# Layer 1's key stores issued late in the experts stage, the ones beside the values set there by GpSimd, and the combination's first rows loaded in two transfers

### What does this kernel compute?

```python
# layer 0, experts: the two best of 8 for each token
h = gelu(_ln(einsum('td,edh->teh', xf, w1) + b1, ln1_g, ln1_b))
y = einsum('teh,ehd->ted', h, w2) + b2
out = einsum('ted,te->td', y, combine)          # combine: two gates a token
x = x + _ln(out + xf, ln_g, ln_b)
# layer 1, cross attention (16 heads of 16 features)
q = (_layernorm(x) @ wq.T)...                   # needs the result above
k = (ctx @ wk.T)...                             # needs the context only
v = (ctx @ wv.T)...
out = softmax(q @ k.T * SCALE) @ v
```

### What was edited?

SyncE now issues the six key stores behind the load of the last tile (39), where it issued them before behind the loads of tiles 0 and 1. The memset that writes ones beside layer 1's values goes from `route0`'s GpSimd stream (ahead of its last eight scatters) to the start of GpSimd's stream in `experts0`. The first four token tiles of the combination (1 MB) come in two transfers of two tiles, on a semaphore each, and VectorE waits for the second half only at tile 2.

```diff
--- before.py
+++ after.py
@@ -1485,7 +1485,7 @@
     Q = 4
     GROUPS = NT // Q
     x_loaded = [sem(f"x_loaded4_{q}") for q in range(GROUPS)]
-    ctx_loaded, more_loaded, ones_set = sem("ctx1_loaded"), sem("more1_loaded"), sem("v1_ones")
+    ctx_loaded, more_loaded = sem("ctx1_loaded"), sem("more1_loaded")
     k_done, k_hi_ready, k_lo_ready = sem("k1_done"), sem("k1_hi_ready"), sem("k1_lo_ready")
     OUT, TURN, POS, COLS = 0, 3, 6, 7
     K_BANKS = (0, 1, 2, 3, 4, 5, COLS, POS)
@@ -1535,9 +1535,6 @@
 
             def send(q):
 
-                if q == GROUPS - 1:
-                    pool.wait_ge(out_done, NT)
-                    nc.gpsimd.memset(kv1.vS[:, :, :, DK1:], 1.0).then_inc(ones_set, 1)
                 pool.wait_ge(slot_ready, q + 1)
                 for t in range(q * Q, (q + 1) * Q):
                     for j in range(2):
@@ -1774,7 +1771,7 @@
         for i in range(N - 3, N + 1):
             partial(i)
 
-    dest_ready, to_ready = sem("dest_ready5"), sem("to_ready5")
+    dest_ready, to_ready, ones_set = sem("dest_ready5"), sem("to_ready5"), sem("v1_ones")
 
     def counted(i, b):
 
@@ -1792,10 +1789,6 @@
 
             load(0, 0)
             load(1, 1)
-            for m in range(KD):
-                heads = slice(m * H // KD, (m + 1) * H // KD)
-                for i, part in enumerate((kv1.hi, kv1.hi, kv1.lo)):
-                    sp.dma_start(d.k1[heads, i * DK1:(i + 1) * DK1, :], part[:, m, :]).then_inc(kv1.k_stored, DMA)
 
             def step(i, q, exists):
                 if exists(i + 2) and exists(i + 4):
@@ -1811,7 +1804,12 @@
             with sp.Fori(0, (N - 6) // 2) as j:
                 step(2 * j + 1, 1, lambda tile: True)
                 step(2 * j + 2, 0, lambda tile: True)
-            for i in range(N - 5, N + 2):
+            partial(N - 5)
+            for m in range(KD):
+                heads = slice(m * H // KD, (m + 1) * H // KD)
+                for i, part in enumerate((kv1.hi, kv1.hi, kv1.lo)):
+                    sp.dma_start(d.k1[heads, i * DK1:(i + 1) * DK1, :], part[:, m, :]).then_inc(kv1.k_stored, DMA)
+            for i in range(N - 4, N + 2):
                 partial(i)
             sp.wait_ge(kv1.k_stored, KD * 3 * DMA)
 
@@ -1828,6 +1826,7 @@
                     nc.gpsimd.indirect_dma_start(d.ybuf0.rearrange("t (j e) -> (t j) e", j=2), bass.IndirectOffsetOnAxis(ap=to[1 - q][:], axis=0), outs[1 - q][:], None,
                                                  bounds_check=2 * S - 1, oob_is_err=False).then_inc(stored[1 - q], DMA)
 
+            nc.gpsimd.memset(kv1.vS[:, :, :, DK1:], 1.0).then_inc(ones_set, 1)
             steps(pool, step)
             for b in range(2):
                 pool.wait_ge(stored[b], N // 2 * DMA)
@@ -1961,7 +1960,7 @@
     UNITS = [(m, ch) for ch in range(NC) for m in range(KD)]
 
     got_loaded = [sem(f"got6_loaded{q}") for q in range(GROUPS)]
-    filled, step6 = sem("filled6"), sem("step6")
+    first_loaded, filled, step6 = sem("got6_first_loaded"), sem("filled6"), sem("step6")
     var_ready, rstd_ready = [sem(f"var_ready6_{i}") for i in range(2)], [sem(f"rstd_ready6_{i}") for i in range(2)]
     lifted, lift_ready = sem("lifted6"), sem("lift_ready6")
     xn_ready, xn_last, xT_done, xT_ready = sem("xn_ready6"), sem("xn_last6"), sem("xT_done6"), sem("xT_ready6")
@@ -1975,8 +1974,8 @@
     with nc.Block() as block:
         @block.sync
         def _(sp):
-            for q in range(GROUPS):
-                sp.dma_start(got[:, tiles(q), :], tokens(d.ybuf0)[:, tiles(q), :]).then_inc(got_loaded[q], DMA)
+            for q, ts in [(0, slice(0, Q // 2)), (0, slice(Q // 2, Q))] + [(q, tiles(q)) for q in range(1, GROUPS)]:
+                sp.dma_start(got[:, ts, :], tokens(d.ybuf0)[:, ts, :]).then_inc(first_loaded if ts.start == 0 else got_loaded[q], DMA)
 
             for u, (m, ch) in enumerate(UNITS):
                 heads = slice(m * H // KD, (m + 1) * H // KD)
@@ -2055,8 +2054,13 @@
             for q in range(GROUPS):
                 st(V.tensor_tensor(x[:, tiles(q), :], x[:, tiles(q), :], kv1.shift.unsqueeze(1).broadcast_to([P, Q, D]), ALU.add))
             for q in range(GROUPS):
-                dve.wait_ge(got_loaded[q], DMA)
-                each(q, lambda t: V.scalar_tensor_tensor(got[:, t, 0:D], got[:, t, 0:D], wgt[:, 0, t:t + 1], y[:, t, 0:D], ALU.mult, ALU.add))
+                for t in range(q * Q, (q + 1) * Q):
+                    if t == 0:
+                        dve.wait_ge(first_loaded, DMA)
+                    if t % Q == 0 and t or t == Q // 2:
+                        dve.wait_ge(got_loaded[q], DMA)
+                    st(V.scalar_tensor_tensor(got[:, t, 0:D], got[:, t, 0:D], wgt[:, 0, t:t + 1], y[:, t, 0:D], ALU.mult, ALU.add))
+                st.wait()
                 each(q, lambda t: V.scalar_tensor_tensor(got[:, t, 0:D], got[:, t, D:2 * D], wgt[:, 1, t:t + 1], got[:, t, 0:D], ALU.mult, ALU.add))
                 moments(0, q, got)
                 each(q, lambda t: V.scalar_tensor_tensor(got[:, t, 0:D], got[:, t, 0:D], mv[0][:, t, 0:1], kv1.gain, ALU.subtract, ALU.mult))
```

### Where does the old version spend its time?

How to read it: one execution, slowest core, us unless ns; L and a number is a source line. 1 busy time by engine, 2 the same in 40 slices (tenths; PEclk the granted TensorE clock), 3 DMA queues, 4 the chain that set the end, 5 groups by cost and what they waited for, 6 DMA issues and landing times. The chain is left out here.

```text
span 1671.5 us, 30334 instructions
## 1 busy us (share of the span) xinstructions
PE 1470.2 (88%) x9954; PEld 723.3 (43%) x9957; DVE 1133.7 (68%) x2659; ACT 913.9 (55%) x1909; POOL 451.0 (27%) x404
## 2 busy tenths in 40 slices
PE   7886999999979829999664999999999999739998
PEld 3433444444438516666430233333333334527776
DVE  8715777777735637766687999999999993611111
ACT  4553777777730103333230799999999997312221
POOL 6532666656621523333312000000000000221111
PEclk9987999999989859999875899999999999859999
DMA  6445222226327431121212010000000100523441
GB/s 217 137 145 161 87 87 88 87 87 202 92 90 265 135 105 51 55 60 47 101 61 49 14 26 14 15 25 14 22 18 14 26 2 2 196 86 125 134 143 47
DMA packets 102490, 139.18 MB, mean 83 GB/s; under 512 B 16064, under 2 KB 80199, under 8 KB 101967
## 3 DMA queue, kind: packets, MB, share of 16 engines
q1 hardware_dynamic: 95950, 123.58, 23.5%
q0 software_dynamic: 6400, 13.83, 2.5%
HBM read 81.42 MB, written 60.47 MB: 85 GB/s over the span
## 5 line engine op out<-in xcount | busy, mean ns | idle before, releaser
L2296 ACT ACTIVATE prob<-psum 128x512 f32<-128x512 f32 (+1 forms) x832 | 445.8, 595 | 93.9 <-PE psum L2420 82.2
L2334 DVE TENSOR_REDUCE mx<-psum 128x2 f32<-128x802 f32 x512 | 470.3, 987 | 21.4 <-PE psum L2404 20.4
L2434 PE MATMUL psum<-prob,big 128*32 128x256 f32 (+1 forms) x3328 | 266.3, 392 | 4.6 <-ACT accs L2290 4.6
L908 POOL TENSOR_SCALAR attention_room<-attention_room 128x416 f32<-128x416 f32 x128 | 200.2, 1564 | 172.8 <-DVE attention_room L942 172.7
L2404 PE MATMUL psum<-k,q 48*128 48x401 f16 x1024 | 183.9, 355 | 30.6 <-DVE mx L2334 15.5
L951 DVE CUSTOM_DVE_ANT_0 mask_area<-psum,mask_area 128x416 f32<-128x416 f32 x256 | 140.6, 587 | 51.7 <-PE psum L991 51.7
L918 ACT ACTIVATE attention_room<-mask_area,attention_room 128x416 f32<-128x416 f32 x256 | 162.1, 636 | 22.2 <-DVE attention_room L951 22.2
L2420 PE MATMUL psum<-q,k 49*128 49x512 f16 (+1 forms) x832 | 167.1, 387 | 0.0
L2377 POOL TENSOR_TENSOR rstd<-var,mhalf 128x1 f32<-128x1 f32 x8 | 5.1, 637 | 526.0 <-DVE var L1438 526.0
L976 PE MATMUL psum<-mask_area,attention_room 128*64 128x512 f32 (+1 forms) x512 | 137.4, 616 | 1.0 <-DVE big L936 1.0
L927 ACT COPY mask_area<-psum 128x512 f32<-128x512 f32 (+1 forms) x128 | 95.5, 746 | 68.5 <-PE psum L1008 61.9
(11 more groups left out here) (282 smaller groups left out, 2101.6 us busy)
## 6 DMA issues: line engine op xcount, KB each, us to landing
xbuf_d<-zeros SPq DMA_DIRECT2D x8, 2064.0 KB, 10.9
big<-in_w SPq DMA_DIRECT2D x16, 1024.0 KB, 9.2
w<-in_w SPq DMA_DIRECT2D x2, 4096.0 KB, 23.6
xbuf_d<-zeros SPq DMA_DIRECT2D x1, 6168.0 KB, 29.3
rows<-xbuf_d SPq DMA_DIRECT2D x8, 771.0 KB, 4.7
rows<-xbuf_d SPq DMA_DIRECT2D x40, 129.0 KB, 2.1
k<-k_d SPq DMA_DIRECT2D x32, 150.1 KB, 3.2
qh_d<-high SPq DMA_DIRECT2D x32, 128.0 KB, 1.8
```

The lines of the kernel that those rows point to most:

```text
L908: nc.gpsimd.tensor_scalar(prob[u % TLAG][:, 0, :], prob[u % TLAG][:, 0, :], recip[:, u % TLAG, 0:1], None, ALU.mult).then_inc(pool_scaled, 1)
L2296: nc.scalar.activation(prob[0:n_keys, i % NP, :], psum[0:n_keys, SCORE + i % SCORE_PLACES, :], ACT.Exp, scale=DK1 ** -0.5).then_inc(exp_do ...
L2334: V.tensor_reduce(out, psum[:, place(n):place(n) + G0, 0:MAX_BLOCK], AX.X, ALU.max).then_inc(max_free, 1)
L2434: mm = T.matmul(psum[s * VW:(s + 1) * VW, ACC, cols], vS[0:n_keys, t, h * VW:(h + 1) * VW], prob[0:n_keys, (n * SUB + s) % NP, cols], star ...
```

### How long did it take before?

| | before |
|---|---|
| median of 3 runs | 1677.26 us (1673.54 to 1678.39) |
| the profiled execution: its time / its span | 1673.22 us / 1671.5 us |
| TensorE busy in the span | 1470.2 us, 88% |
| VectorE / ScalarE / GpSimd busy | 1133.7 / 913.9 / 451.0 us |
| experts of layer 0, first row load to last scatter issued | 604.8 to 810.5 us of the span |
| combination, its first issue | 815.4 us of the span |
| mean granted clock of TensorE | 0.931 of full speed |

### Did it help?

Run time went down by 0.64%.

| | before | after |
|---|---|---|
| median of 4 runs each | 1676.38 us (1673.54 to 1678.39) | 1663.76 us (1659.86 to 1667.68) |
| ratio, 95% interval | | 0.9936 (0.992 to 0.9952) |
| the profiled execution: time / span | 1673.22 / 1671.5 us | 1667.68 / 1665.9 us |
| mean granted clock | 0.931 | 0.935 |

The change makes the kernel 0.64% faster, 10.7 us by the ratio (1676.38 x 0.0064), with 8 to 13.4 us as its 95% interval. The two medians alone differ by 12.6 us, which lies inside it too.

What follows compares the result with a forecast made beforehand. The prediction took the experts' start as bound by row loads and later tiles as paced by compute; 9.0 + 0.8 - 0.5 = 9.3 us gained gave 1668 us, range 1662.5 to 1673.

Steps and rivals of the forecast that it cites:

- The main cause: At the experts' start, six key stores delay tile 2's load; without them TensorE's 8.69 us wait for it should go.
- the start: Start of the experts' pipeline: up to 9.2 us sooner, 8.7 if TensorE's clock stays low; 9.0 in the sum.
- the end: Last scatters of the experts: late stores share the DMA engines with them, costing 0 to 2 us; 0.5 in the sum.
- the memset's term: GpSimd: the memset moves between idle stretches, worth nothing.
- The end of the stores: Behind the last load: stores start at about 787.5 and end near 804.5, ahead of the last scatter at 809.49.
- the strongest way to a slower kernel: Late stores crowd last scatters and code fetch, ending some 14 us after 809.49; about 1680 us; slower by over 0.3%: 0.03.
- The combination's two transfers: Start of the combination: two of VectorE's four 0.42 us operations move into its 2.45 us wait, about 0.8 us.

### Why was the prediction right, and where it was wrong?

It forecast 1668 us (1662.5 to 1673) and faster; the kernel took 1663.76 us, ratio 0.9936 (0.992 to 0.9952), so 10.7 us against 9.3 by its sum. The main cause of the gain is that six stores of layer 1's keys no longer hold up the experts' row loads: that start is 11.2 us shorter. The time lay in the range, but the start and the end were mis-sized and the memset's term was wrong: 2.2 us more won at the start than the 9.0 of the sum, 4.25 us more lost at the end than its 0.5, and 2.7 us won where it had nothing. That these three nearly cancel is luck.

**The main cause was seen.** In the kernel before, six key stores stood in SyncE's queue between the row loads of tiles 0 and 1 and those of tile 2 and on. Their issue occupied SyncE for 8.2 us and the row load behind them landed 6.6 us after its issue, where the median of 40 is 2.1, so TensorE stood idle for 8.69 us until it came. With the stores behind the last row load, the first hidden rows are turned 11.1 us after the first row load instead of 22.3, and the last row load goes out 171.1 us after the first instead of 182.3: the 11.2 us won at the start are kept through 38 tiles, since compute paces those. With the stores' move alone, in the kernel before, the kernel took 1668.4 us, ratio 0.9961 (0.9949 to 0.9974), 6.5 us of the gain. The Trainium skill, page "DMA: Bandwidth & Descriptors", section "Queues, rings and completion order", says that a DMA engine consumes the descriptors of one queue in ring order. By that rule the load behind the stores comes after their data, and the 6.6 us agree.

**The start was sized 2 us too small.** The prediction counted 8.7 to 9.2 us: TensorE's wait for tile 2's rows, and the work that TensorE does behind it before it turns the first hidden rows. It took the start of the first w1 products as fixed. But they began 6.0 us after the first row load before (610.81 - 604.82) and 4.0 us after it in the changed kernel (607.00 - 602.99). TensorE's line of before shows what stood there:

```profile
608.09 0.69 PE L1903 MATMUL psum<-ident,rows 128*128 128x128 f32 x2 [0.26 <-DMA rows<-xbuf_d]
610.81 3.78 PE L1911 MATMUL psum<-w,rowsT 128*128 x4 [2.04 <-issue]
```

2.04 us idle on "issue", a wait for nothing that the profile shows, while the stores moved, just where TensorE reads the tile's expert into a register. SyncE shows the like: 2.03 us between its last store (to 614.56) and the next row load (616.59), where it reads the tile's row. These reads were not moved by themselves, so at the start their part is argued from where they stand.

**The cost at the end was sized wrong: 0.5 us forecast, 4.75 measured.** The prediction allowed 0 to 2 us for the late stores sharing the DMA engines with the last scatters, and nothing else. The scatters were slowed, one to 7.0 us from issue to landing where before none took over 3.0, but VectorE waits for a scatter only two tiles later, and its waits there do not show them. The cost stood where the engines read a tile's expert from on-chip memory into a register, now under the burst of stores: VectorE idle 1.95 us where it was idle about 0.85 elsewhere, TensorE 1.43 us ahead of the w2 products where it was idle 0.30 or not at all, and then those products at a low clock. Two windows of the changed kernel show that (window and its length, then busy us and count of TensorE, its weight loads, VectorE, ScalarE, GpSimd; granted clock, DMA share, GB/s):

```profile
775.00:780.00 5.00, 3.59 (x15) 1.90 (x13) 2.26 (x8) 1.23 (x4) 1.27 (x2) 1.00 0.52 141
780.00:785.00 5.00, 3.97 (x11) 3.11 (x12) 1.88 (x6) 1.28 (x4) 0.89 (x2) 0.66 0.56 203
```

The pieces, each against what it is elsewhere, add up to 1.1 + 1.1 + 1.7 = 3.9 of the 4.75 us; the rest was not taken apart. With the six stores spread over the middle of the stage the end took 22.4 us again and the row loads 1.4 us more, so most of the cost comes neither with the bytes nor with the engines' leaving their loops. It comes with a burst at the end; the burst and the place were not separated. With TensorE's and VectorE's second read of a step moved ahead of the wait that it stood behind, the gap on TensorE and the fall of the clock were gone and VectorE's gap had moved along with its read (0.60 and 1.10 us). That shows the reads as the place of the gaps. It did not take the cost away: the end took 24.4 us, and 1.2 to 2 of the 2.7 us won there are, by estimate, the step that this edit made some 0.4 us shorter throughout. Why a read is slow while the stores move was not measured.

**The end of the stores was forecast right.** The prediction gave the stores 16.9 us from the first one's issue, read from the kernel before; in the changed kernel SyncE's wait for them ended 17.2 us after it (774.46 to 791.7), 9.5 us ahead of the last scatter. What the prediction named as the strongest way to a slower kernel, stores that end after the last scatter, did not come.

**The memset was said to be worth nothing; it was worth 2.7 us.** The prediction took the memset that writes ones beside layer 1's values as moving from one idle stretch of GpSimd to another. GpSimd does stand idle for 5.3 us before its last 16 scatters, but the memset stood behind that wait, at 586.52, between the eighth and ninth of the last 16 scatters, which GpSimd issues 1.27 us apart; the experts' first row load followed the last of them by 6.4 us before and after. With the memset moved alone, the stage's 32 scatters took 52.6 us instead of 55.4, and the kernel 1673.44 us, ratio 0.999 (0.9975 to 1.0006): the trace shows the term, the time alone does not resolve it.

**The combination's two transfers: 0.8 us forecast, about 0.5 measured.** Between the two traces of the main comparison VectorE's second pass over the first tiles starts 1.44 us sooner (7.35 us after VectorE's first operation of the stage, against 8.79). But the one transfer of 1 MB varies: in three traces with it the pass starts after 8.79, 7.94 and 7.66 us, in three with two transfers after 7.35, 7.44 and 7.94. The means differ by 0.55 us (8.13 and 7.58), with overlapping values, so the term is not resolved, and most of the 1.44 was luck. This part of the change was not run alone.

The budget of the two traces: 11.2 us at the start, less 4.75 at the end, 6.5 for the stage; 2.7 for the memset; 1.4 in the combination; together 10.6, beside 10.7 by the ratio. That they agree so well is luck too: behind the combination's first tiles the changed kernel's trace is 4.1 us slower than the other (9.7 us ahead there, 5.6 at the end of the span), in stages that the change does not touch, and runs of one kernel lie up to 9 us apart.

### What carries over to other kernels?

A burst of stores costs more than its queue: look at what every engine does in the 17 us in which its data moves, also at operations that are no busy time in the profile, such as reads into registers, and spread it over the stage where that can be done: here the spread stores cost 1.4 us and the burst at the end 4.75. An idle stretch behind a wait is not one releaser's for certain; move what stands behind the wait and see whether the gap moves. And before an operation is called idle time's, look at its own neighbours in the timeline: the memset of 2.9 us stood in a row of scatters that elsewhere follow each other with 0.3 us between.

### What did the runs show of the hardware?

- A read of an on-chip word into a register is not free. In the quiet middle of the experts, moving one on VectorE and one on TensorE ahead of the waits took the time from the first to the last row load from 171.1 us to 156.4, about 0.4 us a tile, though TensorE had been shown 97% busy.
- Under six stores of 400 KB gaps of up to 2 us stood where such reads stand (1.95 on VectorE, 2.04 on TensorE, 2.03 on SyncE). It was not so each time: with the memset moved alone TensorE's first w1 products began 4.9 us after the first row load with the stores running, not 6.0.
- Scatters in GpSimd's own queue took up to 7.0 us to land beside those stores in the changed kernel, up to 8.7 with the stores' move alone and up to 8.5 with the reads moved, against at most 3.0 in the kernel before and 3.3 with the memset moved alone, where none ran beside the stores.
